# Transposing a batch's finished attention features behind the fourth visit of a step instead of the sixth

## The chip, the cores and the metric

The kernel runs on one core of a Trainium2 chip. The time is device microseconds of one execution, from three runs of each kernel; the trace comes from one further execution with the profiler on. TensorE multiplies matrices and transposes, VectorE (DVE) reduces and normalises, ScalarE (ACT) applies functions and copies results out of the accumulator banks (PSUM), POOL (GpSimd) masks and scatters, and SyncE (SP) starts transfers.

## The reference

For x of 8 batches x 512 tokens x 128 channels, normalised by row to xn, the result is x + attention(xn) + experts(xn), all in float32.

```python
h = xn @ W1 + b1                        # 16 heads of 8 channels: q, k, v
w = einsum('bhqd,bhkd->bhqk', q, k) / 8 ** 0.5
w = softmax(causal mask of w)
attention = concat_heads(w @ v) @ Wp + bp
# experts: silu(x @ gate.T) * (x @ up.T) @ down.T of width 352:
# a shared one for every token, and the best 2 of 8 by a router
```

## The kernel before

Attention comes first and fills the first 275 us or so. The work is cut into 32 steps: step s is batch s // 4 and a group of four heads. A step works on several stages at once: the exact score matrices of step s with their exponentials, the rough scores from which row maxima are taken for steps s + 1 and s + 2, and the weighted values of step s - 1. The order is written out by hand, once for each engine (loops at L1033, L1455, L769 and L1795), and the engines hand over to each other by semaphores.

A step has twelve score matrices S0 to S11, in six visits of two. A visit on TensorE is: a score matrix, rough scores for a maximum (`max_scores`), the second score matrix, the masks of the rough scores (`max_masks`), and then filler work: weighted values (`values`) behind visits 1, 2, 3 and 5; behind visit 4 a projection (`project`, `project_values`) of a coming batch, where the step has one; behind visit 6 what `second_misc` lists. ScalarE evicts each score matrix with its exponential (L1411), VectorE reduces each visit's rough scores (L1751).

All score matrices, projections and odd matrices share three banks in turn. `score_fills` numbers every fill in order (`ST_NO`), and a fill waits until the fill three before it has been evicted (`st_free`). The rough scores share two pairs of banks in the same way (`max_fills`, `mx_free`). ScalarE's order of evictions must be that of the fills.

Every second step TensorE turns two groups' weighted values (`turn`, behind visit 2) and VectorE divides them by their sums into `a_tok` (`turned`, `normalise`, L1763). After a batch's last group, in steps 5, 9, ..., 29, `features` (L920) transposes `a_tok` by four 128x128 transposes into one bank, and `features_out` (L1392) evicts it into `a_T`; SP stores it to `att_T` one step later (`attended_out`, L450), and the last phase reads it. Steps 5 to 8 and 11 to 14 also carry the router's arithmetic on VectorE, step 9 the routed totals on TensorE. From step 13 POOL sends every token's rows to its experts (`scatter`, L706), two to five scatters a step, between its masks. Step 30 starts only after VectorE's sixth reduction of step 29 (L1035). In steps 28 and 29 ScalarE also copies expert weights (`weights_high`).

After attention the expert blocks (39) and the shared expert follow, which the change doesn't touch.

Of the kernel before, what the change touches and what calls it, by code (L numbers as in the profile page):

```python
# [65 lines left out]
def valued_in(s):  # L66

    if s == 1:
        return 1
    return (s + 4) // 4 if s % 4 == 0 and 4 <= s <= 24 else 0  # L70


def first_misc(s):

    if s == -1:
        return [("xT", 1), ("q", 1), ("k", 1)]
    if s == 0:
        return [("xT", 2)]
    if s == 4:
        return [("lgT", 1), ("v", 2)]  # L80
    if s % 4 == 2 and 2 <= s <= 22:
        return [("q", (s + 6) // 4)]
    if s % 4 == 3 and 3 <= s <= 23:
        return [("k", (s + 5) // 4)] + ([("lg", 0)] if s == 3 else [])
    if valued_in(s):
        return [("v", valued_in(s))]
    return []


def second_misc(s):  # L90

    if 0 <= s < 3:
        return [("xT", s + 3)] + ([("lgT", 0)] if s == 2 else [])
    if s == 3:
        return [("xT", 6), ("xT", 7)]
    if s == 4:
        return [("lg", 1)]
    if s % 4 == 1 and 5 <= s <= 29:
        return [("feat", (s - 5) // 4)] + ([("tot",)] if s == 9 else [])
    if s == 10:  # L100
        return [("cnt",)]
    if s == 12:
        return [("bo",)]
    return []
# [38 lines left out]
def attention_moe_kernel(nc, x, w_qkv, b_qkv, w_out, b_out, gate_w, e_gu, e_down, s_gu, s_down, out):  # L143
# [7 lines left out]
    with ExitStack() as ctx:  # L151
# [92 lines left out]
        def v_rows_out(b):  # L244
            return v_wide[b % NV][:].rearrange("p (a r) -> p a r", r=VB + DV)[:, :, 0:VB].rearrange("p a (h c) -> p a h c", c=DW)[:, :, :, 0:D]
# [152 lines left out]
        def used_up(*tag):  # L398

            return ST_NO[tag] + 1  # L400

        def reduced(*tag):

            return MX_NO[tag] + 1
# [435 lines left out]
        def _(pe):  # L840
# [19 lines left out]
            def logits_by_token(half_of):  # L860
                i = ST_NO["lg", half_of]
                pe.wait_ge(st_free, max(i - 2, used_up("lgT", half_of)))
                for n in range(NB):
                    ins = pe.transpose(st_banks[:, i % 3, n * P:(n + 1) * P], a_T[:, n * P:(n + 1) * P], ident[:])
                ins.then_inc(st_full, 1)
# [16 lines left out]
            def project_values(b):  # L882
                i = ST_NO["v", b]
                pe.wait_ge(st_free, max(i - 2, used_up("xT", b)))
                for n in range(NB):
                    ins = pe.matmul(st_banks[:, i % 3, n * P:(n + 1) * P], xnT[:, b * S + n * P:b * S + (n + 1) * P], wqkv[:, 2, :],
                                    start=(n == 0), stop=True, skip_group_check=True)
                ins.then_inc(st_full, 1)
# [31 lines left out]
            def features(b):  # L920
                i = ST_NO["feat", b]
                pe.wait_ge(mx_free, reduced("T", NG * b + NG + 1))
                pe.wait_ge(st_free, i - 2)
                for k in range(NB):
                    ins = pe.transpose(st_banks[:, i % 3, k * P:(k + 1) * P], a_tok[:, k, :], ident[:])
                ins.then_inc(st_full, 1)
# [33 lines left out]
            def scores(n, pair):  # L960
                b, g = divmod(n, NG)
                buf = b % NBUF
                if pair[0] == 0:
                    pe.wait_ge(m_ld[n % 2], 16 * (P // ROWS) * (n // 2 + 1))
                for u in pair:
                    i = ST_NO["S", n, u]
                    pe.wait_ge(st_free, i - 2)
                parts = ST_PARTS[pair[0] // 4]
                for c, (kb, lo) in enumerate(parts):
                    w = S - kb * P  # L970
                    for u in pair:
                        i, j = ST_NO["S", n, u], u % 4
                        ins = pe.matmul(st_banks[:, i % 3, lo:lo + w], k_st[buf][32 * j:32 * j + 32, g, kb * P:(kb + 1) * P],  # L973
                                        q_st[buf][32 * j:32 * j + 32, g, kb * P:S], start=(c == 0), stop=True, skip_group_check=True)
                        if c == len(parts) - 1:
                            ins.then_inc(st_full, 1)
# [56 lines left out]
            for s in range(-2, GROUPS):  # L1033
# [77 lines left out]
                        logits_by_token(0)  # L1111
                if valued_in(s):
                    project_values(valued_in(s))
                if scored:
                    scores(s, (8,))
                if unit(s, 4):
# [30 lines left out]
                    router(0)  # L1147
                if s == 4:
                    logits_by_token(1)
                if s % 4 == 1 and 5 <= s <= 29:  # L1150
                    features((s - 5) // 4)
                if s == 9:
                    tile_totals()
                if s == 10:
# [161 lines left out]
        def _(act):  # L1316
# [39 lines left out]
            def values_out(b):  # L1356
                i = ST_NO["v", b]
                act.wait_ge(st_full, i + 1)
                if b == NV - 1:
                    act.wait_ge(v_cleared, 2 * NV)  # L1360
                if b >= NV:
                    act.wait_ge(av_full, NG * (b - NV + 1))
                act.activation(v_rows_out(b), st_banks[:, i % 3, :].rearrange("p (a h d) -> p a h d", h=H // GP, d=D), ACT.Copy).then_inc(st_free, 1)
# [28 lines left out]
            def features_out(b):  # L1392
                i = ST_NO["feat", b]
                act.wait_ge(st_full, i + 1)
                if b:
                    act.wait_ge(aT_st, 16 * b)
                act.activation(a_T[:], st_banks[:, i % 3, :], ACT.Copy).then_inc(st_free, 1)

            def exponents(n, units):
                for u in units:  # L1400
                    i = ST_NO["S", n, u]
                    act.wait_ge(st_full, i + 1)
                    src, w = st_banks[:, i % 3, :], 2 * P
                    if u < 4:
                        dst = probs[n % 2][:, u, :]
                    elif u < 8:
                        dst, src = probs_by_block[n % 2][:, :, u - 4, :], src.rearrange("p (c w) -> p c w", w=P)
                    else:
                        dst = probs[n % 2][:, 8 + (u - 8) // 2, u % 2 * w:(u % 2 + 1) * w]
                        src = src[:, 0:w]  # L1410
                    act.activation(dst, src, ACT.Exp, scale=SCALE).then_inc(st_free, 1)  # L1411
# [43 lines left out]
            for s in range(GROUPS):  # L1455
                exponents(s, (0, 1, 2, 3))
                exponents(s, (4, 5))
                exponents(s, (6, 7))
                if s == 0:
                    x_out_of(2)  # L1460
                elif s == 4:
                    router_out(1)
                elif s % 4 == 2 and 2 <= s <= 22:
                    whole((s + 6) // 4, 0)
                if s % 4 == 3 and 3 <= s <= 23:
                    whole((s + 5) // 4, 1)
                    if s == 3:
                        logits_out(0)
                if valued_in(s):
                    values_out(valued_in(s))  # L1470
                exponents(s, (8, 9))
                if s >= 1 and s % GP == 0:
                    results_out_of(s - 1)
                if s == 11:
                    act.wait_ge(z_ready, 1)
                    act.activation(prob[:], logit[:], ACT.Exp).then_inc(e_ready, 1)
                    act.activation(second[:], gap[:], ACT.Exp).then_inc(e_ready, 1)
                exponents(s, (10, 11))
                if s <= 3:
                    x_out_of(s + 3)  # L1480
                if s == 3:
                    x_out_of(7)
                if s == 2:
                    router_out(0)
                if s == 4:
                    logits_out(1)
                if s % 4 == 1 and 5 <= s <= 29:
                    features_out((s - 5) // 4)
                if s == 9:
                    totals_out()  # L1490
                if s == 10:
                    counts_out()
                if s == 12:
                    bias_out()
                if s == GROUPS - 4:
                    act.wait_ge(columns_set, 2)
                    for i in range(2):
                        act.wait_ge(egu_ld[i], 16)
                    weights_high(0, 0)
                if s == GROUPS - 3:  # L1500
                    weights_high(1, 1)
# [507 lines left out]
```

## Time and profile before

| | us |
|---|---|
| three runs | 487.70, 487.75, 487.93 |
| median | 487.75 |
| profiled execution | 488.3 |
| its span in the trace | 486.6 |
| mean granted TensorE clock | 0.999 of full speed |

Times in the trace count from the span's start, in microseconds, except means of one instruction (ns). PE is TensorE's matrix work, PEld its weight loads, DVE VectorE. A timeline row gives start, duration, engine, line of the kernel, operation with its tiles and shape, and count; in brackets stands the idle time ahead of it and what ended it. Steps begin at 69.56 (step 5), 77.58 (6), 84.34 (7), 99.72 (9), 108.04 (10), 131.85 (13), 139.53 (14), 161.96 (17), 170.34 (18), 177.04 (19), 185.01 (20), 191.97 (21), 200.11 (22), 221.80 (25), 229.94 (26), 250.12 (29) and 259.12 (30): the start of their S0 on TensorE.

### The profile page before, as it was taken

The numbers are of one execution on the slowest core, as the hardware profiler recorded it, in microseconds if no ns is written. First come the engines' busy times: TensorE is split into PE (matmuls) and PEld (weight loads), VectorE is DVE, ScalarE is ACT, GpSimd is POOL, SyncE is SP. The second block draws the span as 40 slices with busy tenths as digits, with TensorE's granted clock in tenths as the row PEclk, the third lists the DMA queues.
The fourth block names the chain that finished last, engine by engine and source line by source line (L and its number), as shares of the span: only waits on it lengthen the run. The fifth ranks groups of instructions, "written<-read, shape, count | busy, mean of one in ns | idle before, by whom it ended". The sixth has DMA issues, their size and how long they took to land.

```text
span 486.6 us, 13500 instructions
## 1 busy us (share of the span) xinstructions
PE 475.0 (98%) x4523; PEld 325.1 (67%) x4524; DVE 374.0 (77%) x688; ACT 353.5 (73%) x769; POOL 334.1 (69%) x424
## 2 busy tenths in 40 slices
PE   8999999999999999999999999999999999999996
PEld 3455555454545545455444499999999999977773
DVE  7989779999999998999993376666666666266886
ACT  2578888788878888888888676666666666476673
POOL 6677745533689888898888538777787876675532
PEclk9999999999999999999999999999999999999999
DMA  6547433310303655432211122222222225174653
GB/s 192 177 138 225 184 146 127 113 67 27 128 21 116 214 175 169 133 123 95 68 36 62 52 81 65 75 77 70 79 73 65 81 65 152 39 211 142 179 151 102
DMA packets 55900, 54.68 MB, mean 112 GB/s; under 512 B 8432, under 2 KB 42576, under 8 KB 55600
## 3 DMA queue, kind: packets, MB, share of 16 engines
q1 hardware_dynamic: 50736, 44.12, 29.5%
q0 software_dynamic: 4544, 9.35, 5.8%
q8 instruction: 27, 0.44, 0.4%
q10 hardware_dynamic: 576, 0.62, 0.4%
q14 instruction: 17, 0.14, 0.1%
HBM read 20.77 MB, written 18.68 MB: 81 GB/s over the span
## 4 chain that ended last, share of the span: by engine, by line
PE 76%; POOL 9%; ACT 4%; DVE 4%; issue 3%; DMA 2%; SPq 1%; POOLq 0%; DVEq 0%; ACTq 0%
PE av_bank L1000 12%; PE st_banks L973 11%; PE av_bank L1203 11%; POOL sorted_x L711 4%; PE mx_pair L1188 4%; PE mx_pair L1190 4%; PE mx_pair L1189 4%; ACT probs L1411 3%; DVE neg_max L1751 2%; PE st_banks L1188 2%; PE st_banks L1189 2%; PE st_banks L1190 2%; PE st_banks L1171 2%; PE av_bank L1015 2%; PE st_banks L870 2%
## 5 line engine op out<-in xcount | busy, mean ns | idle before, releaser
L1751 DVE TENSOR_REDUCE neg_max<-mx_pair 128x2 fp32r<-128x256 f32 (+3 forms) x256 | 200.8, 817 | 21.1 <-PE mx_pair L957 16.4
L1411 ACT ACTIVATE probs<-st_banks 128x512 f32<-128x512 f32 (+1 forms) x384 | 178.2, 531 | 39.4 <-PE st_banks L973 37.2
L973 PE MATMUL st_banks<-q_st,k_st 32*128 32x384 f32 (+3 forms) x512 | 112.3, 392 | 3.7 <-DMA q_st<-m_sq 0.8
L973 PEld LDWEIGHTS st_banks<-q_st,k_st 32*128 32x128 f32 x512 | 57.7, 182 | 76.9 <-ACT probs L1411 56.0
L814 POOL DMA_INDIRECT y_tok<-y_sb,y_rows x78 | 77.5, 994 | 45.0 <-issue 30.6
L1000 PE MATMUL av_bank<-probs,v_wide 128*18 128x128 f32 (+2 forms) x1272 | 93.7, 385 | 0.0
L947 PE MATMUL mx_pair<-k_st,q_st 31*128 31x256 f32 (+3 forms) x512 | 88.7, 383 | 0.6 <-DVE neg_max L1751 0.5
L711 POOL DMA_INDIRECT sorted_x<-xn_rows,slot_idx x64 | 62.9, 983 | 13.5 <-issue 12.9
L1203 PE MATMUL av_bank<-edn,hidT 128*128 (+1 forms) x468 | 58.6, 275 | 0.0
L1203 PEld LDWEIGHTS av_bank<-edn,hidT 128*128 128x128 f32 (+1 forms) x468 | 55.3, 191 | 0.3 <-issue 0.2
L670 POOL TENSOR_SCALAR_AFFINE_SELECT probs<-probs 128x1024 f32<-128x1024 f32 x32 | 35.2, 1101 | 28.4 <-ACT probs L1411 28.1
L957 PE MATMUL mx_pair<-mask_k,mask_q 32*128 32x128 f32 (+1 forms) x384 | 51.8, 266 | 0.0
L947 PEld LDWEIGHTS mx_pair<-k_st,q_st 31*128 31x128 f32 x512 | 42.5, 182 | 8.0 <-DVE neg_max L1751 5.4
L830 POOL TENSOR_TENSOR s_hid_lo<-s_hid,s_hid_hi 128x512 fp32r<-128x512 f32 (+1 forms) x23 | 30.2, 1341 | 23.1 <-ACT s_hid_hi L1568 23.1
L1776 DVE TENSOR_TENSOR w_lo<-egu,w_hi 128x704 fp32r<-128x704 f32 x39 | 37.2, 957 | 11.2 <-ACT w_hi L1423 10.5
L1188 PE MATMUL mx_pair<-xgT_hi,w_hi 128*128 128x256 f32 (+1 forms) x158 | 45.7, 289 | 0.0
L1870 DVE TENSOR_TENSOR hidT<-sg,mx_pair 96x256 f32<-96x256 f32 (+1 forms) x59 | 28.1, 504 | 22.6 <-ACT sg L1517 22.6
L1000 PEld LDWEIGHTS av_bank<-probs,v_wide 128*18 128x18 f32 x1272 | 24.7, 96 | 29.3 <-issue 17.5
L1517 ACT ACTIVATE sg<-mx_pair 96x256 f32<-96x256 f32 (+1 forms) x59 | 26.8, 454 | 23.8 <-PE mx_pair L1190 20.6
L1190 PE MATMUL mx_pair<-xgT_hi,w_lo 128*128 128x256 f32 (+1 forms) x158 | 44.1, 279 | 0.0
L1189 PE MATMUL mx_pair<-xgT_lo,w_hi 128*128 128x256 f32 (+1 forms) x158 | 43.9, 278 | 0.0
L957 PEld LDWEIGHTS mx_pair<-mask_k,mask_q 32*128 32x128 f32 x384 | 35.9, 183 | 0.0
(230 smaller groups left out, 893.6 us busy)
## 6 DMA issues: line engine op xcount, KB each, us to landing
sorted_x<-zeros SPq DMA_DIRECT2D x13, 387.0 KB, 3.3
xg<-sorted_x SPq DMA_DIRECT2D x39, 129.0 KB, 2.3
q_st<-q_hi SPq DMA_DIRECT2D x14, 256.0 KB
k_st<-k_hi SPq DMA_DIRECT2D x14, 256.0 KB
picked<-y_tok SPq DMA_DIRECT2D x14, 256.0 KB, 4.0
egu<-in_e_gu SPq DMA_DIRECT2D x2, 1408.0 KB, 7.1
x_all<-in_x SPq DMA_DIRECT2D x8, 256.0 KB, 3.8
q_st<-m_sq SPq DMA_DIRECT2D x128, 2.0 KB
```

The source lines that it names most:

```text
L711: pool.indirect_dma_start(sorted_x, bass.IndirectOffsetOnAxis(ap=slot_idx[:, c, n:n + 1], axis=0), xn_rows[:, n, :], None).then_inc(scatte ...
L814: pool.indirect_dma_start(y_tok, bass.IndirectOffsetOnAxis(ap=y_rows[:, t, k:k + 1], axis=0), y_sb[t % 2][:, k, :], None).then_inc(y_st[t ...
L947: pe.matmul(mx_pair[i % 2][:, k, lo:lo + w], q_st[buf][32 * j:32 * j + 31, g, qb * P:(qb + 1) * P], k_st[buf][32 * j:32 * j + 31, g, 0:w], ...
L957: ins = pe.matmul(dst, mask_q[rows], mask_k[rows, 0:blocks], start=False, stop=True, skip_group_check=True)
L973: ins = pe.matmul(st_banks[:, i % 3, lo:lo + w], k_st[buf][32 * j:32 * j + 32, g, kb * P:(kb + 1) * P], q_st[buf][32 * j:32 * j + 32, g, k ...
L1000: ins = pe.matmul(dst, v_rows(b % NV, kb, g, j), src, start=(kb == 0 and part.start == 0 and n % GP == 0), stop=(kb == 2), skip_group_chec ...
L1188: pe.matmul(dst, w_hi[par][:, a, cols], x_hi, start=True, stop=False)
L1189: pe.matmul(dst, w_hi[par][:, a, cols], x_lo, start=False, stop=False)
L1190: ins = pe.matmul(dst, w_lo[par][:, a, cols], x_hi, start=False, stop=True)
L1203: ins = pe.matmul(y_bank[:, k * E:(k + 1) * E], hidT[par][0:m, c, k * P:(k + 1) * P], w[0:m, bass.ds(col + c * E, E)], start=(c == 0), sto ...
L1411: act.activation(dst, src, ACT.Exp, scale=SCALE).then_inc(st_free, 1)
L1751: ins = dve.tensor_reduce(neg_max[:, g, 0, h:h + 2, qb], mx_pair[i % 2][:, :, lo:lo + (qb + 1) * P], AX.X, ALU.max, negate=True)
```

## The change

In steps 5, 9, ..., 29 the four transposes of `features` move on TensorE from behind the sixth visit to behind the fourth, and the eviction on ScalarE from behind S11 to behind S7. Both lists of fills are changed alike, so in those steps the features' bank comes in turn between S7 and S8. No instruction is added or dropped, and the other engines' orders stay.

```diff
@@ first_misc
     if valued_in(s):
         return [("v", valued_in(s))]
-    return []
+    return [("feat", (s - 5) // 4)] if s % 4 == 1 and 5 <= s <= 29 else []
@@ second_misc
-    if s % 4 == 1 and 5 <= s <= 29:
-        return [("feat", (s - 5) // 4)] + ([("tot",)] if s == 9 else [])
+    if s == 9:
+        return [("tot",)]
@@ TensorE, behind the fourth visit
                 if valued_in(s):
                     project_values(valued_in(s))
+                if s % 4 == 1 and 5 <= s <= 29:
+                    features((s - 5) // 4)
                 if scored:
                     scores(s, (8,))
@@ TensorE, behind the sixth visit
-                if s % 4 == 1 and 5 <= s <= 29:
-                    features((s - 5) // 4)
                 if s == 9:
                     tile_totals()
@@ ScalarE, behind the exponentials of S7
                 if valued_in(s):
                     values_out(valued_in(s))
+                if s % 4 == 1 and 5 <= s <= 29:
+                    features_out((s - 5) // 4)
                 exponents(s, (8, 9))
@@ ScalarE, behind the exponentials of S11
-                if s % 4 == 1 and 5 <= s <= 29:
-                    features_out((s - 5) // 4)
                 if s == 9:
                     totals_out()
```

## Rows read from the trace of the kernel before

**Rows 1.** Page, part 1: busy us, share of the span, instructions of each engine.
```profile
PE 475.0 (98%) x4523; PEld 325.1 (67%) x4524; DVE 374.0 (77%) x688; ACT 353.5 (73%) x769; POOL 334.1 (69%) x424
```
**Rows 2.** Timeline of TensorE, step 21: S6, S9, transposes, then step 22.
```profile
196.87 0.32 PE L973 MATMUL st_banks<-q_st,k_st 32*128 32x128 f32 x1
...
198.11 0.38 PE L973 MATMUL st_banks<-q_st,k_st 32*128 32x256 f32 x1
...
199.52 0.66 PE L925 MATMUL st_banks<-ident,a_tok 128*128 128x128 f32 x4
200.11 0.50 PE L973 MATMUL st_banks<-q_st,k_st 32*128 32x512 f32 x1
...
202.55 0.32 PE L973 MATMUL st_banks<-q_st,k_st 32*128 32x128 f32 x1
```
**Rows 3.** Timeline of TensorE, step 19: S6, S9, then step 20's S0 and S4.
```profile
181.96 0.32 PE L973 MATMUL st_banks<-q_st,k_st 32*128 32x128 f32 x1
...
183.69 0.38 PE L973 MATMUL st_banks<-q_st,k_st 32*128 32x256 f32 x1
...
185.01 0.45 PE L973 MATMUL st_banks<-q_st,k_st 32*128 32x512 f32 x1
...
187.66 0.32 PE L973 MATMUL st_banks<-q_st,k_st 32*128 32x128 f32 x1
```
**Rows 4.** Timeline of ScalarE: S7's eviction in steps 19 and 21.
```profile
183.04 0.59 ACT L1411 ACTIVATE probs<-st_banks 128x512 f32<-128x512 f32 x1
...
197.95 0.59 ACT L1411 ACTIVATE probs<-st_banks 128x512 f32<-128x512 f32 x1
```
**Rows 5.** Timeline of VectorE: fifth-visit reductions of steps 21 and 22.
```profile
198.57 0.96 DVE L1751 TENSOR_REDUCE neg_max<-mx_pair 128x2 fp32r<-128x768 f32 x1
...
206.00 3.11 DVE L1751 TENSOR_REDUCE neg_max<-mx_pair 128x2 fp32r<-128x768 f32 x5 [0.54 <-PE mx_pair L957]
```
**Rows 6.** Timeline, steps 5 to 7: ScalarE's S7, VectorE's reductions, TensorE's wait.
```profile
75.42 0.59 ACT L1411 ACTIVATE probs<-st_banks 128x512 f32<-128x512 f32 x1
76.06 0.95 DVE L1751 TENSOR_REDUCE neg_max<-mx_pair 128x2 fp32r<-128x768 f32 x1
82.45 0.95 DVE L1751 TENSOR_REDUCE neg_max<-mx_pair 128x2 fp32r<-128x768 f32 x1
83.47 0.96 DVE L1751 TENSOR_REDUCE neg_max<-mx_pair 128x2 fp32r<-128x768 f32 x1
88.36 0.18 PEld L947 LDWEIGHTS mx_pair<-k_st,q_st 31*128 31x128 f32 x2 [0.23 <-DVE neg_max L1751]
```
**Rows 7.** Timeline: S11's eviction in step 9, S1 of step 10.
```profile
107.50 0.38 ACT L1411 ACTIVATE probs<-st_banks 128x256 f32<-128x256 f32 x1
...
108.69 0.50 PE L973 MATMUL st_banks<-q_st,k_st 32*128 32x512 f32 x1
```
**Rows 8.** Timeline, steps 13 and 14: ScalarE's S7, VectorE's reduction, TensorE's wait.
```profile
137.38 0.59 ACT L1411 ACTIVATE probs<-st_banks 128x512 f32<-128x512 f32 x1
138.19 0.95 DVE L1751 TENSOR_REDUCE neg_max<-mx_pair 128x2 fp32r<-128x768 f32 x1
142.61 0.18 PEld L947 LDWEIGHTS mx_pair<-k_st,q_st 31*128 31x128 f32 x2 [0.34 <-DVE neg_max L1751]
```
**Rows 9.** Timeline of TensorE: S0 of step 18.
```profile
170.34 0.50 PE L973 MATMUL st_banks<-q_st,k_st 32*128 32x512 f32 x1 [0.17 <-DMA q_st<-m_sq]
```
**Rows 10.** Timeline, steps 29 and 30: VectorE's fifth reduction, S0, its eviction.
```profile
256.98 0.96 DVE L1751 TENSOR_REDUCE neg_max<-mx_pair 128x2 fp32r<-128x768 f32 x1
259.12 0.50 PE L973 MATMUL st_banks<-q_st,k_st 32*128 32x512 f32 x1 [0.54 <-DVE neg_max L1751]
259.79 0.59 ACT L1411 ACTIVATE probs<-st_banks 128x512 f32<-128x512 f32 x1
```
**Rows 11.** Timeline: POOL's last mask that waits, ScalarE's table load after attention.
```profile
228.46 1.08 POOL L670 TENSOR_SCALAR_AFFINE_SELECT probs<-probs 128x1024 f32<-128x1024 f32 x1 [0.76 <-ACT probs L1411]
...
275.53 1.28 ACT L1526 ACT_TABLE_LOAD   x1
```

## The prediction

> **What bounds the kernel now.** I read the page's busy table first, then its chain, then the waits, and last the timelines of TensorE, ScalarE and VectorE for the steps that change. The busy table shows TensorE at 98% of the span and VectorE, ScalarE and POOL between 69% and 77% [rows 1]; the chain is TensorE's for most of its length. These shares hide what a step of attention looks like: there the four engines hand work to each other within fractions of a microsecond, and a step lasts as long as the slowest hand-over. The reader should take from the timelines two distances. First, a visit's second score matrix starts 0.65 us after ScalarE begins to evict the bank that it will overwrite: 183.04 to 183.69 [rows 3, 4]. Second, VectorE's reduction of a visit starts 0.46 us after that score matrix: 198.11 to 198.57 [rows 2, 5].
>
> I count the scores of step s as S0 to S11 (two to a visit), and time within a step from its fourth visit (S6 = 0).
>
> **A step without routing work (21 and 25).** In step 21 before: S9 at 198.11 (1.24), the four transposes at 199.52 (2.65), S0 of step 22 at 200.11 (3.24; the transposes hold TensorE 0.59), third visit of step 22 at 202.55 (5.68) [rows 2]. What moves is four transposes, one eviction and their two waits; nothing is added or removed, and no DMA is among them. Behind the fourth visit the transposes need VectorE's normalised rows: the fourth visit's own maxima already wait for that buffer, so this wait is over when TensorE comes to it. They also need S5's bank, evicted by then. So they start at about 0.49 and end at 1.08.
>
> What changes is the ring of three banks. Before, S8 and S9 took over the banks of S5 and S6; now the features' bank lies between, so S9 takes S7's. S7's eviction starts at 197.95 [rows 4], and S9 follows 0.65 later, at 198.60, time 1.73 instead of 1.24: 0.49 late. From S9 on nothing stands behind the sixth visit. Step 19 has just this shape, with a key projection behind its fourth visit: S9 at 183.69 (1.73), S0 of the next step at 185.01 (3.05), third visit at 187.66 (5.70) [rows 3]. Its projection is longer than four transposes, but S9 waits for S7's eviction in both, so I take its times over. Result: the next step begins 0.19 earlier (3.05 for 3.24) and has given it back by its third visit (5.70 for 5.68), because its second score now waits for S10's eviction, which comes later. Price **+0.02 each, +0.04 for steps 21 and 25**. Bounds from these rows: -0.19 if the early start is kept, +0.49 if the lateness of S9 is.
>
> VectorE meanwhile loses 0.49 us at the fifth visit. It gets it back where it idles: 0.54 us before the fifth visit of the next step [rows 5]. Where it has no such idle time, the lateness reaches TensorE. That is the question for the other five steps.
>
> **Step 5.** VectorE also routes here and runs without a gap. Its fifth-visit reduction began at 76.06, back to back; now S9 comes at 75.42 + 0.65 = 76.07 and the reduction at 76.53, so 0.47 late. The first idle time after that is ahead of the reduction at 83.47: the one before, of 0.95, began at 82.45, so 0.07 of the lateness goes there. The other 0.40 reaches TensorE at 88.36, where it already waits for VectorE [rows 6]. **+0.40**; bounds 0 and +0.47.
>
> **Step 9.** The totals of the routing follow the transposes behind the sixth visit, and both are evicted ahead of the next step's scores. S1 of step 10 starts at 108.69, once the features' bank is free. With the features gone it takes over S11's. That eviction ran from 107.50 for 0.38 [rows 7] and moves 0.49 with S9, so it ends at 108.37; a score follows an eviction's end by 0.06 (183.04 + 0.59 to 183.69 [rows 3, 4]), so S1 starts at 108.43. **-0.26**; bounds -0.59 (all of the transposes' time) and +0.02.
>
> **Step 13.** VectorE's fifth-visit reduction began at 138.19 behind a routing sum; now S9 is at 137.38 + 0.65 = 138.03 and the reduction at 138.49, 0.30 late. Routing weights follow without a gap, and TensorE waits for VectorE at 142.61 already [rows 8]. **+0.30**; bounds 0 and +0.49.
>
> **Step 17.** Step 18 starts at 170.34, when the transfer of its row maxima has landed [rows 9]; it was issued early in step 17 and does not move. The transposes' place can neither help nor hurt by more than the 0.17 of that wait. **0**.
>
> **Step 29.** Step 30 may not begin before VectorE has finished step 29's sixth visit: TensorE stands idle 0.54 us until 259.12. The fifth reduction, at 256.98, moves by 0.49, and so does that start. Some comes back: step 30's first eviction began 0.67 us after 259.12, at 259.79, behind a weight copy, where the matmul itself needs 0.50 [rows 10]; that copy now ends earlier, as the eviction before it does. This leaves 0.33. From there to the experts two chains run nearly level: POOL's scatters, and ScalarE's last evictions with the table load at 275.53 [rows 11]. I let 0.30 through: **+0.30**; bounds 0 (POOL's chain alone sets the end) and +0.50.
>
> **What I cost at nothing.** On ScalarE the eviction follows S7's without a wait, as the transposes are done by then. SP's store of the features stands behind the next step's row maxima in its queue, so it leaves no earlier. POOL's mask behind S11 comes due some 0.45 later, but POOL is then still at a scatter; without that cover it would be up to 0.45 late, which the 0.76 us that it waits for ScalarE at the next mask takes up [rows 11]. The scatters run without such a wait from 228.46 on, so lateness up to step 25 carries to the end one for one.
>
> **Sum.** 0.40 - 0.26 + 0.30 + 0 + 0.04 + 0.30 = **+0.78 us**. The profiled execution took 488.3 (span 486.6, 1.7 around it), so it would take 489.1. The three timed runs have a median 0.55 below it; there I expect 487.75 + 0.78 = **488.5**. This kernel's measurement can tell some 0.2%, 1.0 us, from no change, so the forecast is a slight loss that is likely not to be told from none.
>
> **Rivals.**
> 1. *The hole is filled and the gain kept (faster).* Between S7 and S9 TensorE waits for a bank, so the transposes cost nothing there, and the next step starts 0.19 earlier: four times 0.19 for steps 5, 13, 21 and 25, and 0.26 for step 9, make 1.02 us: **486.7**. For it: TensorE is 98% busy [rows 1]. Against: in step 20 the way from S0 to the third visit is 2.65 us, in step 22 it is 2.44 [rows 2, 3], which takes the 0.19 back. It decides if the second score of steps 6, 14, 22 and 26 starts on the heels of the first. The Trainium skill (Perfetto Trace Analysis, Optimization Strategies) says the same in general: keep the matmul engine as highly utilised as possible and free it from waiting on others. By that rule alone the change should pay, and the time would be this rival's; the trace agrees that the engine waits in that place, but shows the wait moving on rather than ending.
> 2. *VectorE never recovers (slower).* The place is the fifth-visit reduction; the price 0.49 in each of steps 17, 21 and 25 too, 1.47 on top of 0.78: **490.0**. It decides once the lateness exceeds the idle time ahead of the next step's fifth visit. For it: step 26 has no projection and so no sure idle time. Against: 0.54 us of it in step 22 [rows 5].
> 3. *VectorE's routing fits into the new gap and the tail hides behind POOL (no change).* The losses of steps 5, 13 and 29 vanish, and 0.04 less 0.26 remains: **487.5**. Against: TensorE's waits for VectorE at 88.36 and 142.61 are there before the change [rows 6, 8].
>
> That the change doesn't do what it says is excluded: no data that the moved steps need comes later than their new place.
>
> **How the numbers follow.** Forecast 0.52 (0.40 of it within 0.2%, 0.12 above), rival 1 0.16 (0.10 faster, 0.06 within), rival 2 0.18 (slower), rival 3 0.14 (0.12 within, 0.02 faster). That makes faster 0.12, same 0.58, slower 0.30. The range reaches the near part of rivals 1 and 2: 486.9 to 489.6.
>
> **What would show it.** S9 of steps 5, 13, 21, 25 and 29 0.49 later against S6; VectorE idle for some 0.45 ahead of their fifth reduction; step 22 started about 3.05 after S6 of step 21 and its third visit at 5.70; S1 of step 10 0.26 earlier; TensorE's waits for VectorE in steps 7 and 14 and ahead of step 30 reached 0.3 to 0.5 later. I am wrong if the steps after steps 21 and 25 come out more than 0.2 from before, or if the span to step 25 changes by over 1 us.

## The result, and the profile after

The change makes the kernel slower: 490.95 us (median of 20 executions, 487.78 to 500.08) against 487.94 for the kernel before on the same chip (20 executions). The comparison leaves out executions more than 1.5% above the fastest of their kernel, here seven of the changed kernel's 20 (495.10 to 500.08 us) and none of the kernel before. It gives a ratio of 1.004, with an interval of 1.0024 to 1.0055. The forecast was 488.5 with a range up to 489.6, so the median of all 20 lies outside it by 1.35 us, and that of the 13 counted, 489.94, by 0.34.

The times don't lie round a middle. Of the 13 executions of the changed kernel that the comparison counts, two took 487.78 and 487.83 us at a mean granted clock of 1.000, and the other eleven 489.05 to 492.55 at 0.996 down to 0.988. Of the kernel before, 17 of 20 took less than 488.6. So there are two questions: what the change does while TensorE's clock is whole, and why the clock falls.

**While the clock is whole.** The first profile of the changed kernel is of the execution of 487.78 us (span 486.0). Its page, parts 1 [rows 1] and 4:

```profile
PE 473.8 (97%) x4523; PEld 324.3 (67%) x4524; DVE 375.1 (77%) x688; ACT 353.2 (73%) x769; POOL 333.6 (69%) x424
...
PE 84%; ACT 5%; DVE 3%; POOL 3%; issue 2%; DMA 1%; SPq 1%; DVEq 0%; POOLq 0%; ACTq 0%
```

The same chain in the kernel before:

```profile
PE 76%; POOL 9%; ACT 4%; DVE 4%; issue 3%; DMA 2%; SPq 1%; POOLq 0%; DVEq 0%; ACTq 0%
```

Busy times are nearly those of before. The chain that ends last is now TensorE's up to the experts; before, POOL's scatters had a part in it.

TensorE and VectorE in steps 21 and 22, the answer to [rows 2, 5] (start, duration, engine, line, operation):

```profile
196.05 0.32 PE L973 MATMUL st_banks<-q_st,k_st 32*128 32x128 f32 x1
...
196.54 0.66 PE L925 MATMUL st_banks<-ident,a_tok 128*128 128x128 f32 x4
...
197.77 0.38 PE L973 MATMUL st_banks<-q_st,k_st 32*128 32x256 f32 x1
...
199.09 0.39 PE L973 MATMUL st_banks<-q_st,k_st 32*128 32x512 f32 x1
...
201.75 0.32 PE L973 MATMUL st_banks<-q_st,k_st 32*128 32x128 f32 x1
...
198.22 0.96 DVE L1751 TENSOR_REDUCE neg_max<-mx_pair 128x2 fp32r<-128x768 f32 x1 [0.53 <-PE mx_pair L957]
...
205.20 0.96 DVE L1751 TENSOR_REDUCE neg_max<-mx_pair 128x2 fp32r<-128x768 f32 x1 [0.53 <-PE mx_pair L957]
```

From S6 at 196.05 the transposes start at 0.49, S9 at 1.72, step 22 at 3.04 and its third visit at 5.70: the forecast said 0.49, 1.73, 3.05 and 5.70. Step 22 begins early and has given it back.

VectorE's lateness is made good too, but not where the forecast put it. The 0.54 us of idle time ahead of step 22's fifth reduction [rows 5] are still there, 0.53. Against step 21's start the reductions come 0.48 us late at that step's fifth and sixth visits, 0.28 at step 22's first two, 0.10 at its third and 0.02 from its fourth on: it caught up in the shorter waits on the way.

Steps 5 to 7 and 13 to 14 on VectorE and on TensorE's weight loads, the answer to [rows 6, 8]:

```profile
75.99 0.96 DVE L1751 TENSOR_REDUCE neg_max<-mx_pair 128x2 fp32r<-128x768 f32 x1 [0.39 <-PE mx_pair L957]
76.86 0.41 DVE L1680 SCALAR_TENSOR_TENSOR cand<-cand,expert_no 128x256 f32<-128x256 f32 x1
...
81.86 0.42 DVE L1689 TENSOR_TENSOR hot<-cand,pick 128x256 f32<-128x256 f32 x1
82.20 0.95 DVE L1751 TENSOR_REDUCE neg_max<-mx_pair 128x2 fp32r<-128x768 f32 x1
...
83.08 0.96 DVE L1751 TENSOR_REDUCE neg_max<-mx_pair 128x2 fp32r<-128x768 f32 x1
...
87.96 0.18 PEld L947 LDWEIGHTS mx_pair<-k_st,q_st 31*128 31x128 f32 x2 [0.22 <-DVE neg_max L1751]
...
137.78 0.96 DVE L1751 TENSOR_REDUCE neg_max<-mx_pair 128x2 fp32r<-128x768 f32 x1 [0.21 <-PE mx_pair L957]
...
139.96 0.17 DVE L1721 SCALAR_TENSOR_TENSOR pick<-pick,second 128x32 f32<-128x32 f32 x1
...
140.77 0.19 DVE L1724 TENSOR_TENSOR topw<-second,topw 128x32 f32<-128x32 f32 x1
...
141.95 0.18 PEld L947 LDWEIGHTS mx_pair<-k_st,q_st 31*128 31x128 f32 x2 [0.21 <-DVE neg_max L1751]
```

The same four routing instructions (L1680, L1689, L1721, L1724) in the kernel before, of which no row stands ahead of the prediction:

```profile
76.92 0.52 DVE L1680 SCALAR_TENSOR_TENSOR cand<-cand,expert_no 128x256 f32<-128x256 f32 x1
...
82.03 0.50 DVE L1689 TENSOR_TENSOR hot<-cand,pick 128x256 f32<-128x256 f32 x1
...
140.37 0.35 DVE L1721 SCALAR_TENSOR_TENSOR pick<-pick,second 128x32 f32<-128x32 f32 x1
...
141.35 0.27 DVE L1724 TENSOR_TENSOR topw<-second,topw 128x32 f32<-128x32 f32 x1
```

Against the step's start, the fifth reduction of step 5 comes 0.47 us later than before (6.97 for 6.50) and that of step 13 0.29 (6.63 for 6.34), both as forecast. But the routing instructions behind them are shorter now, by 0.11, 0.08, 0.18 and 0.08 us, and the second reduction of [rows 6] follows the one ahead of it after 0.88 instead of 1.02. What looked like a VectorE without a gap held slack inside its instructions and between them. These pieces are the whole difference: 0.47 - 0.11 - 0.08 - 0.14 = 0.14 us in step 5 and 0.29 - 0.18 - 0.08 = 0.03 in step 13. TensorE's waits come 0.14 and 0.04 later, not 0.40 and 0.30.

Steps 10, 18 and 30, the answer to [rows 7, 9, 10]:

```profile
107.58 0.38 ACT L1411 ACTIVATE probs<-st_banks 128x256 f32<-128x256 f32 x1
...
108.01 0.49 PE L973 MATMUL st_banks<-q_st,k_st 32*128 32x512 f32 x1
...
169.28 0.50 PE L973 MATMUL st_banks<-q_st,k_st 32*128 32x512 f32 x1
...
256.67 0.96 DVE L1751 TENSOR_REDUCE neg_max<-mx_pair 128x2 fp32r<-128x768 f32 x1 [0.53 <-PE mx_pair L957]
...
258.82 0.50 PE L973 MATMUL st_banks<-q_st,k_st 32*128 32x512 f32 x1 [1.12 <-DVE neg_max L1751]
```

S1 of step 10 comes 8.69 us after step 9's start, before 8.97. Step 18 no longer waits for its transfer in this execution. The fifth reduction of step 29 is 0.49 late and step 30 starts 0.50 late, as forecast. What the forecast did not say stands in the bracket: TensorE now stops for **1.12 us** ahead of step 30, where it stopped 0.54. It is the longest stop between 25 us and the experts. It follows from the rows: the reduction and the last scores move by the same 0.49, and the transposes that filled 0.59 us of the wait [rows 2] have left, so 0.54 + 0.59 = 1.13.

Steps begin at 69.02 (step 5), 83.94 (7), 99.32 (9), 115.32 (11), 131.15 (13), 146.33 (15), 161.28 (17), 176.19 (19), 191.15 (21), 206.06 (23), 220.98 (25), 235.41 (27), 249.32 (29) and 265.54 (31); those of before that are still wanted are 116.00 (11), 147.00 (15), 206.86 (23), 236.21 (27) and 265.96 (31). From step 5's start to the span's end both kernels took 417.0 us: 486.6 - 69.56 before, 486.0 - 69.02 after. With a whole clock the change is worth nothing either way, though step 31 begins some 0.1 us later against step 5: the chain runs over POOL's scatters before and over TensorE after, so the experts wait for one or the other, and these run nearly level.

**Where the clock falls.** Two further profiles of the changed kernel, of executions of 490.14 and 490.99 us. TensorE by stretch: the stretch, its length, busy us (instructions), granted clock, share of the DMA engines, GB/s. A clock of 1.00 is 2.4 GHz and 0.50 the lower level, 1.2 GHz. First the undisturbed execution, then these two:

```profile
258.00:260.00 2.00, 1.18 (x17) 1.00 0.15 41
260.00:262.00 2.00, 2.00 (x23) 1.00 0.12 34
262.00:264.00 2.00, 2.00 (x18) 1.00 0.24 76
```
```profile
258.00:260.00 2.00, 0.88 (x18) 1.00 0.10 33
260.00:262.00 2.00, 2.00 (x19) 0.60 0.13 39
262.00:264.00 2.00, 2.00 (x19) 0.54 0.13 38
264.00:266.00 2.00, 2.00 (x19) 1.00 0.46 166
```
```profile
258.00:260.00 2.00, 0.88 (x10) 0.77 0.10 33
260.00:262.00 2.00, 2.00 (x13) 0.50 0.15 41
262.00:264.00 2.00, 2.00 (x19) 0.50 0.22 68
264.00:266.00 2.00, 2.00 (x13) 0.53 0.47 166
```

Ahead of the stop the clock is 1.00. From 260.42 us in the one, 0.7 after the stop's end, and from 259.06 in the other, in the stop's last 0.12, it is at half: up to 264 and up to 266 us, and then whole again. From its start to step 31's, step 30 takes 6.7 us in the first profile, 8.1 and 9.5 in these: 1.4 and 2.8 us lost.

### The profile page after: what moved, and what is told of

The parts are those of the page before. It is cut to its first block, busy times and chain, and to the rows that moved or that the text cites. A ratio compares the mean times of both kernels' runs of the same rounds, so it can differ in the third digit from the quotient of the medians.

```text
span 486.0 us, 13500 instructions
## 1 busy us (share of the span) xinstructions
PE 473.8 (97%) x4523; PEld 324.3 (67%) x4524; DVE 375.1 (77%) x688; ACT 353.2 (73%) x769; POOL 333.6 (69%) x424
## 4 chain that ended last, share of the span: by engine, by line
PE 84%; ACT 5%; DVE 3%; POOL 3%; issue 2%; DMA 1%; SPq 1%; DVEq 0%; POOLq 0%; ACTq 0%
PE av_bank L1000 17%; PE st_banks L973 16%; PE av_bank L1203 11%; PE mx_pair L1188 4%; PE mx_pair L1190 4%; PE mx_pair L1189 4%; ACT probs L1411 3%; PE st_banks L1171 2%; PE st_banks L1188 2%; PE st_banks L1190 2%; PE st_banks L1189 2%; PE mx_pair L947 2%; PE mx_pair L1010 2%; PE st_banks L870 2%; PE mx_pair L957 2%
## 5 line engine op out<-in xcount | busy, mean ns | idle before, releaser
L973 PE MATMUL st_banks<-q_st,k_st 32*128 32x384 f32 (+3 forms) x512 | 115.2, 392 | 3.9 <-DVE neg_max L1751 1.1
```

## The experiments

"Long" below are executions of 489 us or more among those that the comparison counts; the kernel before had 16 of 83 over all comparisons.

**The changed kernel again.** No edit.

> The changed kernel once more, unaltered. Theory 1 (the longer idle of TensorE ahead of step 30, 1.12 us against 0.54, lets the granted clock fall for a stretch behind it in many executions) and theory 2 (the hole at the fifth visit of all seven steps does it): both expect what was seen, executions from 487.8 to about 492.5 us whose length goes with the mean granted clock (1.000 down to 0.988), median 489.5 to 491. Theory 3 (nothing but the chip of the first session): no difference from the kernel before, 487.5 to 488.0 at a clock of 0.999 or more.

491.06 us, ratio 1.0048 (1.0028 to 1.0068); 7 of 9 long. So the loss is no matter of one chip, and theory 3 falls.

**Step 29 late again.** The features early in six steps only (the edits here and below are shown by what they do; the lists of fills and ScalarE's order are changed alike):
```
-                if s % 4 == 1 and 5 <= s <= 29:
+                if s % 4 == 1 and 5 <= s <= 25:
                     features((s - 5) // 4)      # step 29's stay behind visit 6
```


> The features come early in steps 5, 9, 13, 17, 21 and 25; in step 29 they stay behind the sixth visit, as before the change. Theory 1: the idle ahead of step 30 is back at 0.5 to 0.6 us, the clock 0.999 or more in nearly all executions, median 487.4 to 488.0. Theory 2: six of the seven holes are left, so the time stays spread, median 489.5 to 491 with clocks down to 0.99. Theory 3: same as the kernel before.

488.26 us, ratio 1.0006 (0.9987 to 1.0025); 4 of 12 long, 0.54 us of stop ahead of step 30. The median is just above theory 1's 487.4 to 488.0, and its clock of 0.999 or more in nearly all executions was not met (down to 0.992); theory 2's 489.5 to 491 is refuted. Six steps of the change cost nothing that can be measured.

**Step 29 alone.**
```
-                if s % 4 == 1 and 5 <= s <= 29:
+                if s == 29:
                     features((s - 5) // 4)      # the others stay behind visit 6
```


> Only step 29 has its features early; the other six steps are as before the change. Theory 1: as the whole change, idle ahead of step 30 of 1.0 to 1.2 us, executions spread from 488 to 492.5 us with clocks from 1.000 to 0.988, median 489.5 to 491. Theory 2: one hole of seven, at most a seventh of the loss, 487.9 to 488.4. Theory 3: same as the kernel before.

490.35 us, ratio 1.0052 (1.0034 to 1.0069); 5 of 6 long. The seventh step alone brings the whole loss. The one profile, of an execution of 499.23 us, has the stop of 1.12 us with the clock at half right behind it, and two further falls, one from step 0 on and one in step 27.

**The wait later.**
```
             for s in range(-2, GROUPS):
-                if s == GROUPS - 2:
-                    pe.wait_ge(mx_free, reduced("M", GROUPS - 1, NMX - 2))
...
+                if s == GROUPS - 2:
+                    pe.wait_ge(mx_free, reduced("M", GROUPS - 1, NMX - 2))
                 if s > 0 and not unit(s, 1):
                     keep_awake(empty, 1)
```


> The changed kernel with one wait of TensorE moved: that for VectorE's sixth reduction of step 29, which stood ahead of all of step 30, now stands behind the second visit of step 30, just ahead of the first filler matmul that writes the pair of banks which it protects. Theory 1: TensorE's idle ahead of step 30 falls from 1.12 us to under 0.3, the clock stays at 0.999 or more, median 487.0 to 487.6. Theory 2: at most 0.5 us off the changed kernel's time, the spread stays, median 489 to 490.5. Theory 3: 487.0 to 487.6 for this and 487.8 for the changed kernel.

487.90 us, ratio 0.9989 (0.9975 to 1.0004); 0 of 12 long. The loss is gone, but the 0.5 us that I hoped for on top did not come (theory 1 had 487.0 to 487.6). The page's chain and a transpose at the experts' head show why:

```profile
PE 77%; POOL 10%; ACT 4%; issue 3%; DVE 2%; DMA 1%; ACTq 1%; SPq 1%; POOLq 0%; DVEq 0%
```
```profile
276.07 0.44 PE L1171 MATMUL st_banks<-ident,xg 128*128 128x128 f32 x2 [0.22 <-DMA xg<-sorted_x]
```

TensorE comes earlier to the experts and waits there for the rows that POOL has scattered. The two chains run level, as [rows 11] had it: what one gains, the other keeps.

These four leave a rival: not the stop, but the transposes at visit 4 of step 29 and the thinner end of the step that they leave. The kernels that follow part the two.

**The wait later, without the change.** The same edit in the kernel before.

> The kernel before, with the wait for VectorE's sixth reduction of step 29 moved from the head of step 30 to behind its second visit. Theory A (a stop of TensorE ahead of step 30 lets its clock fall for some microseconds behind it, the more often the longer it is; the 0.54 us of the kernel before do it in about a quarter of its executions): the executions of 489 to 491 us at a clock of 0.992 go, all at 0.997 or more, median 487.2 to 487.7. Theory B (not the stop, but the transposes at the fourth visit of step 29 and what they make thinner): same as the kernel before, spread and all.

488.22 us, ratio 1.0022 (0.9986 to 1.0058), 2 of 6 long. Unclear, and theory A's expectation that the long ones go is not met: some executions are long without this stop. None of them was profiled.

**The stop without early features.** In the kernel before, step 29's features alone are put off to step 30:
```
-                if s % 4 == 1 and 5 <= s <= 29:
+                if s % 4 == 1 and 5 <= s <= 25:     # behind visit 6
                     features((s - 5) // 4)
...
+                if s == 30:                         # behind visit 4
+                    features(6)
```


> The kernel before, with the features of step 29 alone put off, to behind the fourth visit of step 30; no step has them early, and nothing fills the end of step 29. Theory A: TensorE stops for 1.0 to 1.2 us ahead of step 30, executions spread from 488 to 492.5 us with clocks of 1.000 to 0.988, median 489.5 to 491. Theory B: no features are early, so 487.7 to 488.3 and few executions under a clock of 0.995.

Ratio 1.005 (1.0006 to 1.0093), an interval too wide to tell much: only three executions count, of 488.39, 488.96 and 494.46 us; the other three took 496.52 to 501.66. The profile is of the one of 488.96 us: the stop is 1.12 us, the clock stays whole, and step 30 takes 7.6 us. The mechanism is read from a further execution, of 491.43 us:

> The kernel with step 29's features put off to step 30, once more for a profile: its six executions went up to 501 us. If the stop ahead of step 30 alone does it, the clock is at half behind that stop, for long enough to cost what the execution takes above 488.4 us; if step 28 falls here too, that is ahead of anything this kernel changes.

Timeline of TensorE at step 30 and the clock by stretch, of that execution:

```profile
260.21 0.50 PE L973 MATMUL st_banks<-q_st,k_st 32*128 32x512 f32 x1 [1.12 <-DVE neg_max L1755]
...
260.76 1.05 PE L1000 MATMUL av_bank<-probs,v_wide 128*18 128x256 f32 x8
```
```profile
258.00:260.00 2.00, 1.09 (x16) 1.00 0.10 33
260.00:262.00 2.00, 1.79 (x18) 0.71 0.10 33
262.00:264.00 2.00, 2.00 (x15) 0.50 0.17 43
264.00:266.00 2.00, 2.00 (x27) 0.94 0.22 68
```

No step has its features early, the stop is 1.12 us, and the clock falls right behind it: eight value matmuls take 1.05 us where the undisturbed changed kernel has them in 0.63, and step 30 takes 9.0 us for 7.6. (This execution also has a fall in step 0, long before anything that the edit touches.) The rival falls.

**Early features, the stop filled.** Two filler matmuls, bound to the fifth reduction instead of the sixth:
```
                 if s == GROUPS - 2:
+                    pe.wait_ge(mx_free, reduced("M", GROUPS - 1, NMX - 3))
+                    keep_awake(other, 2)            # the other pair of banks
                     pe.wait_ge(mx_free, reduced("M", GROUPS - 1, NMX - 2))
```


> The changed kernel, with two filler matmuls put into the stop ahead of step 30: they go to the other pair of banks and wait only for the fifth reduction. Theory A: the stop of 1.12 us falls apart into pieces of 0.3 to 0.6 us, clock 0.998 or more in three quarters of the executions or more, median 487.5 to 488.2. Theory B: the features are still early, so 489.5 to 491 with clocks down to 0.988.

```profile
257.62 0.61 PE L1015 MATMUL mx_pair<-ident_bf 128*128 128x512 bf16 x2
258.75 0.49 PE L973 MATMUL st_banks<-q_st,k_st 32*128 32x512 f32 x1 [0.52 <-DVE neg_max L1754]
```

488.03 us, ratio 1.0 (0.9986 to 1.0015), 1 of 6 long. Step 30 starts as late as in the changed kernel (step 29 takes 9.49 us against 9.50); only the stop is shorter, and the loss is gone. This is the cleanest of the pairs, though of six executions only: the lateness cost nothing that can be measured, the idleness the whole loss.

**Four fillers instead of two.**

> The changed kernel with four filler matmuls instead of two in the stop ahead of step 30. Theory A: what is left of the stop is one piece of 0.25 to 0.35 us, clock 0.998 or more in all but one or two executions, median 487.4 to 487.9. Were the stop not the cause, 489.5 to 491.

488.57 us, ratio 1.0009 (0.9996 to 1.0023); 4 of 11 long, more than expected, and a median above the expected 487.4 to 487.9. Its profile shows no stop of over 0.2 us ahead of step 30 and a fall elsewhere, in step 28, which then takes 7.97 us for 6.47:

```profile
244.00:246.00 2.00, 2.00 (x19) 0.51 0.10 33
246.00:248.00 2.00, 2.00 (x28) 0.63 0.13 36
```

**The first six early, the wait later.**

> Features early in the six steps from 5 to 25, late in step 29, and the wait moved behind the second visit of step 30. Theory A: no stop ahead of step 30, clock 0.998 or more in nearly all executions, median 486.9 to 487.5, the shortest of all. Theory B: as the kernel with step 29 left late, 488.0 to 488.5 with the same spread.

488.28 us, ratio 1.0015 (0.9985 to 1.0045), 2 of 6 long: not the shortest. In its profile the clock falls between 236 and 242 us, in step 27, where TensorE does not stop. It does not beat the kernel before, and none of the runs clearly does.

**The stop elsewhere.** In the kernel before, step 21 alone has its features early, and step 22 waits as step 30 does:
```
-                if s == GROUPS - 2:
-                    pe.wait_ge(mx_free, reduced("M", GROUPS - 1, NMX - 2))
+                if s in (22, GROUPS - 2):
+                    pe.wait_ge(mx_free, reduced("M", s + 1, NMX - 2))
```


> The kernel before, with the stop made in another place: step 21 alone has its features early, and step 22 begins with a wait for VectorE's sixth reduction of step 21, as step 30 does for that of step 29. Step 29 is as before. Theory A (the stop is enough): TensorE stops for 0.9 to 1.2 us ahead of step 22 and its clock is at half for some microseconds behind it in most executions, median 489.5 to 491.5 with clocks from 0.998 to 0.988. Theory C (the stop counts only behind the thin steps 26 to 29): the stop costs its own length at most, 488.2 to 489.2, with clocks as of the kernel before, 0.998 or more in most executions.

491.12 us, ratio 1.0046 (1.0029 to 1.0063); 11 of 12 took 490.05 us or more, at clocks of 0.996 to 0.990. The wait itself costs about 1 us: step 21 takes 9.2 us for 8.1, and the one execution at 0.999 took 488.95. The rest goes with the clock. Timeline and clock at the head of step 22:

```profile
200.94 0.49 PE L983 MATMUL st_banks<-q_st,k_st 32*128 32x512 f32 x1 [1.12 <-DVE neg_max L1765]
```
```profile
200.00:202.00 2.00, 1.06 (x16) 0.93 0.33 102
202.00:204.00 2.00, 2.00 (x19) 0.50 0.10 33
204.00:206.00 2.00, 2.00 (x28) 0.72 0.13 37
```

Theory C falls: the same stop does the same in a step full of work. This profile, of 491.79 us, has a second fall in step 27, which no stop of over 0.2 us precedes.

**More profiles of the changed kernel.** One fall of 1.4 us did not explain a median 3 us above the undisturbed executions.

> The changed kernel once more, for a profile of an execution with a clock below 0.996. Theory A: the granted clock is 1.00 up to the stop ahead of step 30 and 0.50 for 3 to 8 us behind it, and 0.99 or more elsewhere between 60 us and the end of step 31. Rival: the clock falls in other steps too, behind the holes at the fifth visit.

> The changed kernel once more, for a second profile. Theory A: where the mean clock is below 0.996, it is at 0.50 for 3 to 8 us behind the stop ahead of step 30; where it is 1.000, nowhere.

> The changed kernel once more, for a further profile of an execution with a lowered mean clock. If a second fall is one more effect of the stop, it lies behind step 30, in step 31 or the experts; if it is a matter of its own that the changed kernel only shares with others, it lies in step 28, 244 to 248 us, ahead of the stop, with step 28 about 1.47 us longer.

> The changed kernel, a fourth profile. As for the third: every fall of TensorE's clock lies either behind the stop ahead of step 30 (step 30 about 1.4 us longer) or in step 28 (about 1.47 us longer), and the time above 487.8 us is the sum of these.

> The changed kernel, a fifth profile. Every fall of TensorE's clock lies either behind the stop ahead of step 30 (step 30 about 1.4 us longer) or in step 28 (about 1.47 us longer), and the time above 487.8 us is the sum of these.

They took 490.14, 491.05, 492.48, 490.99 and 494.96 us. All five have the stop of 1.12 us and a fall right behind it, and step 30 takes 8.1, 8.1, 9.6, 9.5 and 10.9 us for 6.7; the fifth's clock is down until about 276.6 us, in step 31, and what follows step 30 takes 2.7 us more than in the first profile. So the falls behind the stop differ in length; that, not a second effect of the change, makes most of the spread. One of the five, the second, has a fall in step 28 as well, as the kernel with four fillers:

```profile
244.00:246.00 2.00, 2.00 (x21) 0.52 0.10 33
246.00:248.00 2.00, 2.00 (x28) 0.63 0.13 35
```

The third also has a fall in step 0, and past the last matmuls, where it costs nothing, the clock falls in the profiles of all kernels, before and after the change. The expectation that one fall costs 1.4 us each time was wrong.

**Together.** Kernels with a stop of 1.12 us ahead of step 30 or 22: 35 of 43 executions long. Kernels without it: 13 of 53, and the kernel before 16 of 83. In two of those with the stop, the one without early features and the one with the stop elsewhere, the edit has a cost of its own, which brings them nearer to 489 us; without these two it is 23 of 28.

## Why the prediction was wrong

| step | forecast | measured at whole clock |
|---|---|---|
| 5 (steps 5 and 6) | +0.40 | +0.14 |
| 9 (9 and 10) | -0.26 | -0.28 |
| 13 (13 and 14) | +0.30 | +0.03 |
| 17 (17 and 18) | 0 | -0.17 |
| 21, 25 (with the step behind) | +0.02 each | +0.02 each |
| 29 (start of 30; then left) | +0.50; 0.33 | +0.50; 0.38 |
| sum to step 31 | +0.81 | +0.14 |
| sum to the end | +0.78 | 0.0 |

Measured is the time from one step's start to that of the second step behind it, after less before. The sum to step 31 takes what is left of step 29, 0.33 in the forecast, of which it let 0.30 through to the end. The steps between these pairs differ by 0.02 or less each.

- *The ring of banks* (S9 takes S7's bank) and TensorE's times in steps 21 and 25 came out to 0.02 us; so did step 9. How VectorE recovers there did not: the 0.54 us in which it was to do so went unused.
- *Steps 5 and 13* were mis-sized: the lateness was right, its way to TensorE was not. "Runs without a gap" was read from starts and ends of reductions; the routing instructions between them became shorter, and reductions that wait for nothing follow each other after 0.88 us, where the prediction counted the 0.95 of one's duration (0.14 us of slack at 83.47, not 0.07).
- *Step 17* gained in this execution. The transfer's landing sets step 18's start, and it differs by itself: with the change step 17 took between 7.98 and 8.77 us in the profiles, and 8.38 in the kernel before's.
- *Step 29* is the step that failed. I priced the wait ahead of step 30 by its length and asked only how much of the lateness gets through. I did not ask what TensorE does meanwhile: the transposes had been its work in that wait. Taken out, they turn 0.54 us of idleness into 1.12, and behind that the clock fell in all five profiles of executions with a lowered clock, which costs about 1.4 us or more each time. The term was +0.30; what it measured at a whole clock is 0.38 at step 31 and nothing at the end, as the experts had waited for POOL's rows before.
- *The direction* was forecast, a slight loss, but by luck: the costs that it was added up from come to nothing, and the loss is the clock's, which has no term.
- *The rivals.* Rival 2 named 490.0, near the result, by a mechanism that did not happen: steps 17, 21 and 25 lost next to nothing, and the idle time on which it hung was not drawn on. Rival 3's 487.5 is nearest to what the engines do at a whole clock. None of the three had the clock, so the range ended 1.35 us short.

The Trainium skill tells of a like effect (TensorE: Matmul & The Clock Gate, "A second HAM failure mode: psum-queue depth-cycling"): where the engine is often idle for short times between groups of matmuls, its clock can swing between the lower and the upper level, and that costs throughput. The traces agree on the effect, with a single idle time: 1.12 us ahead of step 30, then a clock at half, and 1.4 and 2.8 us lost in the two executions shown. The rule of the Trainium skill that I weighed, to free the matmul engine from waiting (Perfetto Trace Analysis, "Optimization Strategies"), speaks of keeping it busy; the change took the last work out of its one long wait, and by that reading the rule spoke against it.

What stays open: why one execution falls behind the same stop and another does not, why the falls last longer in one than in another, and what lies behind the falls in steps 27 and 28, where TensorE does not stop and which kernels without the long stop show too, and behind those in step 0. Whether the kernel before's 16 long executions fall there, or behind its 0.54 us, is not known: none of them was profiled.

## What to carry to other kernels

Before work is moved on the matmul engine, list the waits at its old place as well as at its new one: work that costs nothing inside a wait may be what keeps the clock up, and taking it out can cost several times its own length (here 0.59 us of transposes, against 1.4 us and more). After such a change look at all executions and at their granted clock, not at one profile: both first profiles here were whole and would have called the change neutral. A stop that cannot be removed can be filled with matmuls that nobody reads, where a bank is free for them; here two or four of them brought the ratio back from 1.004 to 1.000 and 1.0009.

## What the runs showed of the hardware

- A single stop of TensorE of 1.12 us, behind 8 us in which it was busy for 7.86, was followed, within 0.8 us of its end, by a clock at 1.2 GHz for several microseconds, ahead of step 30 and, in another kernel, ahead of step 22. It is not so in every execution: three profiles with the same stop, of 487.75, 487.78 and 488.96 us, show none. With the stop cut to 0.52 us by two fillers, 1 of 6 executions was long.
- Four instructions of VectorE became shorter where their turn came later, the most a 128x32 one, 0.35 us before and 0.17 after, with nothing changed in what it computes. Why stays open.
